# Stage 2 of a twelve-stage decoder: expert matrices built in DRAM by indexed writes, then dense products

**Profiler page.** How to read it: one execution, slowest core, us unless ns; L and a number is a source line. 1 busy time by engine, 2 the same in 40 slices (tenths; PEclk the granted TensorE clock), 3 DMA queues, 4 the chain that set the end, 5 groups by cost and what they waited for, 6 DMA issues and landing times.

```text
span 2162.9 us, 34371 instructions
## 1 busy us (share of the span) xinstructions
PE 1952.3 (90%) x11639; PEld 1532.2 (71%) x11639; DVE 1098.1 (51%) x2037; ACT 775.9 (36%) x2860; POOL 459.0 (21%) x502
## 2 busy tenths in 40 slices
PE   7999997986988975998999989999979995888998
PEld 6999984554665553655899968889859982555675
DVE  4444545765236755654566644444441018785444
ACT  2222225764126752322555532222222322563222
POOL 0111123114001101111344311111102220211773
PEclk9999997996999998999999999999989996898999
DMA  9000001000010000103000030000035537000333
GB/s 311 4 0 0 0 1 46 2 1 1 0 65 36 1 2 29 36 23 122 34 0 0 0 156 1 0 0 0 1 115 181 188 108 245 2 1 25 96 103 125
DMA packets 38328, 111.41 MB, mean 52 GB/s; under 512 B 7214, under 2 KB 20726, under 8 KB 32118
## 3 DMA queue, kind: packets, MB, share of 16 engines
q1 hardware_dynamic: 31494, 91.54, 12.4%
q0 software_dynamic: 6720, 18.36, 2.6%
HBM read 97.56 MB, written 12.32 MB: 51 GB/s over the span
## 4 chain that ended last, share of the span: by engine, by line
PE 80%; DVE 10%; issue 4%; ACT 4%; DMA 1%; POOL 1%; DVEq 0%; SPq 0%; POOLq 0%; ACTq 0%
PE bank L425 13%; PE bank L479 8%; PE bank L434 6%; PE bank L1424 5%; PE bank L470 4%; PE bank L1580 4%; PE bank L447 4%; PE bank L1593 4%; PE bank L694 3%; PE bank L1933 3%; PE bank L1328 3%; PE bank L1403 3%; PE bank L753 2%; ACT work L878 2%; PE bank L386 2%
## 5 line engine op out<-in xcount | busy, mean ns | idle before, releaser
L379 POOL TENSOR_TENSOR work<-work,small 128x512 f32<-128x512 f32 x98 | 101.9, 1039 | 637.2 <-DVE small L373 637.2
L425 PE MATMUL bank<-work,arena_a 128*128 128x256 f32 x1024 | 231.6, 379 | 2.5 <-issue 1.9
L425 PEld LDWEIGHTS bank<-work,arena_a 128*128 128x128 f32 x1024 | 194.3, 190 | 29.5 <-issue 2.3
L878 ACT ACTIVATE work<-bank,small 128x128 f32<-128x128 f32 x512 | 179.7, 381 | 71.5 <-DVE small L705 71.4
L607 ACT ACTIVATE work<-bank 128x512 f32<-128x512 f32 x96 | 57.3, 597 | 397.8 <-PE bank L470 397.8
L367 ACT ACTIVATE work<-bank,small 128x128 f32<-128x128 f32 x392 | 138.4, 365 | 160.2 <-DVE small L360 160.2
L694 PE MATMUL bank<-ident,work 128*128 128x128 f32 x768 | 110.5, 290 | 25.4 <-ACT work L992 11.3
L705 DVE TENSOR_REDUCE small<-bank 128x8 f32<-128x1024 f32 (+1 forms) x96 | 117.2, 1222 | 25.6 <-PE bank L753 23.1
L479 PE MATMUL bank<-arena_a,work 128*128 128x256 f32 x512 | 127.5, 393 | 1.4 <-ACT work L607 1.4
L694 PEld LDWEIGHTS bank<-ident,work 128*128 128x128 f32 x768 | 90.4, 149 | 50.2 <-ACT work L992 23.7
L434 PE MATMUL bank<-arena_a,work 128*128 128x256 f32 x512 | 121.1, 379 | 0.0
(11 more groups left out here) (354 smaller groups left out, 3843.0 us busy)
## 6 DMA issues: line engine op xcount, KB each, us to landing
arena_a<-in_fc SPq DMA_DIRECT2D x23, 1028.0 KB, 4.9
arena_b<-in_fc SPq DMA_DIRECT2D x8, 1024.0 KB, 13.1
arena_a<-pairs SPq DMA_DIRECT2D x24, 256.0 KB, 5.3
arena_a<-in_w13e SPq DMA_DIRECT2D x4, 1408.0 KB
arena_a<-in_codes SPq DMA_DIRECT2D x8, 384.0 KB, 3.2
arena_a<-in_scales SPq DMA_DIRECT2D x8, 384.0 KB, 3.7
arena_b<-in_w2e SPq DMA_DIRECT2D x2, 1408.0 KB
arena_a<-in_wq SPq DMA_DIRECT2D x4, 512.0 KB, 10.6
```

The source lines that it names most:

```text
L379: pool.tensor_tensor(probs, probs, rsum[:, r, 0:nh].unsqueeze(2).to_broadcast([P, nh, w]), ALU.mult).then_inc(probs_ready.sem, 1)
L425: last = pe.matmul(PJ[n][:, j * nt:(j + 1) * nt], w[:, k, h * P:(h + 1) * P], v[:, k, :], start=(k == 0), stop=(k == DC - 1))
L878: last = act.activation(PRP[u % 2][:, j * P:(j + 1) * P], SCP[u % 2][:, j * P:(j + 1) * P], ACT.Exp, bias=nmaxp[u % 2][:, j:j + 1], scale=1.0,
```

**Timings so far.**

| what | value |
|---|---|
| median of three runs | 2169.33 us |
| profiled execution | 2164.71 us, span 2162.9 us |
| TensorE matmul busy | 1952.3 us, 90% of the span |
| VectorE busy | 1098.1 us, 51% |
| ScalarE busy | 775.9 us, 36% |
| GpSimd busy | 459.0 us, 21% |
| share of TensorE in the chain that ended last | 80% |
| 288 to 332 us (end of stage 0, entry of stage 1) | TensorE busy 33.49 of 44 us, granted clock 0.83 |
| 496 to 527 us (entry of stage 2) | TensorE busy 16.90 of 31 us, clock 0.72 |
| 527 to 641 us (the rounds over the slots) | TensorE busy 107.92 of 114 us, VectorE 30.80, clock 0.96 |

**Reference program.**

```python
def _L0_ffn_ref(x, gate_w, W, atoms, expert_atom_weights, importance, mask_idx):
    TOP_K = 2                                  # 8 experts, 64 atoms, 2048 slots, H = 256
    B, S, H = x.shape
    xt = x.reshape(-1, H)
    logits = jnp.clip(xt @ gate_w.T, -50.0, 50.0)
    top_w, top_idx = jax.lax.top_k(logits, TOP_K)
    rw = jax.nn.softmax(top_w, axis=-1)
    deltas = jax.nn.softmax(expert_atom_weights, axis=-1) @ atoms
    weighted = deltas * jax.nn.sigmoid(importance)
    rows = mask_idx // H
    cols = mask_idx % H
    vals = jnp.einsum('tk,tks->ts', rw, weighted[top_idx])
    xg = xt[:, cols]
    contrib = jax.ops.segment_sum((xg * vals).T, rows, num_segments=H)
    out = xt @ W.T + contrib.T
    return out.reshape(B, S, H)
...
x = x + _L0_attn_ref(_layernorm(x), ...)       # stage 0
x = x + _L0_xattn_ref(_layernorm(x), ctx, ...) # stage 1
x = x + _L0_ffn_ref(_layernorm(x), ...)        # stage 2
x = x + _L1_attn_ref(_layernorm(x), ...)       # stage 3
```

**Patch.** Stage 2 no longer goes over the slots. One product of 16 chunks, with a matrix that says which slot indices are equal (VectorE makes it in the last eight steps of stage 0), gives each slot the sum of the values of all slots that have its index. GpSimd writes these sums in stage 1, by 16 indexed writes of 128 rows of 8 numbers, into a cleared table of 65536x8 in DRAM; the table is loaded back, and GpSimd adds W to it and turns it into eight dense 256x256 matrices. Stage 2 then multiplies each sequence with all eight, and VectorE adds each result to x, times its routing weight. Statistics of x for stage 3 are taken sequence by sequence.

```diff
...
             def step(b, g, last=False):
+                if last and s == 0 and builds:
+                    pe_slot_step(u, g)
...
                 pe.wait_ge(out_done.sem, out_done.at(u))
+                if last and s == 0 and builds:
+                    pe_slot_bank(g)
...
                 dve_probsT(u)
+                if last and s == 0 and builds:
+                    dve_slot_bank(g)
                 if projects:
...
-                if last and s == 0 and 2 in stages and g < 2:
-                    dve_slot_numbers(g)
+                if last and s == 0 and builds:
+                    dve_slot_step(g)
...
+                    act_slot_step(g)
...
             project_qk(1)
+            if s == 1 and builds:
+                pe_slot_values()
             scores(0)
...
+                scatters = s == 1 and builds and 1 <= b <= 4
                 for half in range(2):
                     pool.wait_ge(proj_done.sem, proj_done.at(3 * b + 2))
                     pool.tensor_tensor(KPH[b % 2][:, half, :].rearrange("p (j t) -> p j t", j=4),
                                        KB[:, half, :].unsqueeze(1).to_broadcast([P, 4, P]),
                                        heads4[:, :].unsqueeze(2).to_broadcast([P, 4, P]), ALU.mult).then_inc(kpad_ready.sem, 1)
+                    if scatters:
+                        pool_scatter_slots(4 * b - 4 + half)
+                if scatters:
+                    pool_scatter_slots(4 * b - 2)
                 if b >= 1:
                     spread(b - 1)
+                if scatters:
+                    pool_scatter_slots(4 * b - 1)
+                elif s == 1 and builds and b >= 6:
+                    pool_fold(b - 6)
...
+        def equal_pieces(i):
+            if i < 8:
+                v = arena_b[:, 6656 + 1024 * i:7680 + 1024 * i].bitcast(BF16)
+                return [v[:, 512 * q:512 * (q + 1)] for q in range(4)]
+            at = (i - 8) * DM
+            return [arena_a[:, o + at:o + at + DM].bitcast(BF16) for o in (0, 2048, 4096, 6144)]
+        def dve_equal(i):
+            pieces = equal_pieces(i)
+            if i < 8:
+                whole = arena_b[:, 6656 + 1024 * i:7680 + 1024 * i].bitcast(BF16)
+                dve.tensor_scalar(whole, index_f, index_ownf[:, i:i + 1], None, ALU.is_equal).then_inc(equal_ready, 1)
+            else:
+                for q in range(4):
+                    last = dve.tensor_scalar(pieces[q], index_f[:, 512 * q:512 * (q + 1)], index_ownf[:, i:i + 1], None,
+                                             ALU.is_equal)
+                last.then_inc(equal_ready, 1)
...
+        def dve_slot_step(g):
+            def own():
+                dve.wait_ge(dve_own, V.now())
+            if g == 0:
                 dve.wait_ge(loaded["w2"], 16 * 7)
-                dve.tensor_scalar(rowsi, rowsi, 8, None, ALU.arith_shift_right).then_inc(dve_own, V.up())
-                dve.tensor_scalar(colsi, colsi, DM - 1, None, ALU.bitwise_and).then_inc(dve_own, V.up())
+                dve.tensor_copy(index_f, index_all).then_inc(dve_own, V.up())
+                dve.tensor_copy(index_ownf, index_own).then_inc(dve_own, V.up())
+                dve.tensor_scalar(table_row, index_own, DM - 1, None, ALU.bitwise_and).then_inc(dve_own, V.up())
+                dve.tensor_reduce(em[:, 0:1], eaw, AX, ALU.max, negate=True).then_inc(atoms_by_dve, 1)
+                dve.memset(weight_parts, 0.0).then_inc(dve_own, V.up())
+                own()
+                dve.tensor_scalar(index_own, index_own, 8, None, ALU.arith_shift_right).then_inc(dve_own, V.up())
+                own()
+                dve.scalar_tensor_tensor(table_row, table_row, float(DM), index_own, ALU.mult, ALU.add).then_inc(dve_own, V.up())
+            elif g == 2:
+                dve.wait_ge(atoms_by_act, mix_exps)
+                dve.reciprocal(em[:, 2:3], em[:, 1:2]).then_inc(dve_own, V.up())
+                dve.tensor_scalar(importance, importance, 1.0, None, ALU.add).then_inc(dve_own, V.up())
+                own()
+                dve.tensor_scalar(eaw, eaw, em[:, 2:3], None, ALU.mult).then_inc(atoms_by_dve, 1)
+                dve.reciprocal(importance, importance).then_inc(dve_own, V.up())
+                own()
+            elif g == 5:
+                rest = slot_weights.rearrange("p (i e) -> p i e", i=CH)
+                left = weights_rest.rearrange("p (i e) -> p i e", i=CH)
+                dve.wait_ge(atoms_by_dve, deltas_read)
+                for part in range(3):
+                    to = weight_parts[:, :, 8 * part:8 * part + 8]
+                    if part == 2:
+                        dve.tensor_copy(to, rest).then_inc(atoms_by_dve, 1)
+                        break
+                    dve.tensor_copy(to, rest).then_inc(dve_own, V.up())
+                    own()
+                    dve.tensor_tensor(left, rest, to, ALU.subtract).then_inc(dve_own, V.up())
+                    own()
+                    rest = left
+            dve_equal(g)
+            dve_equal(8 + g)
...
+        def pe_slot_step(u, g):
+            if g == 3:
+                pe.wait_ge(atoms_by_dve, mix_scaled)
+                pe.wait_ge(out_done.sem, out_done.at(u))
+                pe.transpose(OP[0:64, 0:8], eaw, ident[0:8, 0:8]).then_inc(atoms_by_pe, 1)
+            elif g == 4:
+                pe.wait_ge(out_done.sem, out_done.at(u))
+                for i in range(CH):
+                    last = pe.matmul(OP[:, 8 * i:8 * i + 8], atoms[:, i * P:(i + 1) * P], eawT, start=True, stop=True,
+                                     skip_group_check=True)
+                last.then_inc(atoms_by_pe, 1)
...
+        def pe_slot_sums():
+            pe.wait_ge(atoms_by_dve, slot_weights_ready)
+            for i in range(CH):
+                pe.wait_ge(equal_ready, 2 * (i % 8) + 1 + i // 8)
+                for q, piece in enumerate(equal_pieces(i)):
+                    last = pe.matmul(psum[4][32 * q:32 * q + 32, :], weight_parts[:, i, :], piece, start=(i == 0),
+                                     stop=(i == CH - 1), skip_group_check=True)
+            last.then_inc(atoms_by_pe, 1)
+        def act_slot_values():
+            act.wait_ge(atoms_by_pe, slot_sums_ready)
+            act.activation(slot_sums, psum[4][:, :], ACT.Copy).then_inc(atoms_by_act, 1)
+            act.wait_ge(atoms_by_pe, slot_values_ready)
+            act.activation(slot_values, psum[5][:, 0:128], ACT.Copy).then_inc(atoms_by_act, 1)
+        def pe_slot_values():
+            pe.wait_ge(atoms_by_act, slot_sums_copied)
+            for j in range(4):
+                last = pe.matmul(psum[5][:, 32 * j:32 * j + 32], slot_sums[:, j * P:(j + 1) * P], pick, start=True, stop=True,
+                                 skip_group_check=True)
+            last.then_inc(atoms_by_pe, 1)
+        def pool_scatter_slots(n):
+            j, q = divmod(n, 4)
+            i, at = 4 * q + j, 32 * j + 8 * q
+            if n == 0:
+                pool.wait_ge(table_cleared, 16 * 8)
+                pool.wait_ge(atoms_by_act, slot_values_copied)
...
+                pool.wait_ge(slots_scattered, 16 * n)
+            pool.indirect_dma_start(D["table2"], bass.IndirectOffsetOnAxis(table_row[:, i:i + 1], 0),
+                                    slot_values[:, at:at + 8], None).then_inc(slots_scattered, 16)
...
+        def pool_fold(k):
+            pool.wait_ge(table_loaded, 32)
+            pool.tensor_tensor(dense[:, k, :, :], table[:, k, :, :].rearrange("p r e -> p e r"),
+                               WT[:, k, :].unsqueeze(1).to_broadcast([P, 8, DM]), ALU.add).then_inc(table_folded, 1)
...
+        def pe_dense():
+            pe.wait_ge(table_folded, 2)
             for b in range(B):
+                if b == 1:
+                    pe.wait_ge(aux3_ready.sem, aux3_ready.at(1))
+                for p in range(4):
+                    n = 4 * b + p
+                    if n >= 8:
+                        pe.wait_ge(mix_done.sem, mix_done.at(n - 7))
+                    for k in range(DC):
+                        last = pe.matmul(psum[n % 8][:, :], xnT[:, k, b * P:(b + 1) * P],
+                                         dense[:, k, 2 * p:2 * p + 2, :].rearrange("p e r -> p (e r)"),
+                                         start=(k == 0), stop=(k == DC - 1))
+                    last.then_inc(mix_ready.sem, 1)
+        def dve_dense():
             for b in range(B):
+                for p in range(4):
+                    n = 4 * b + p
+                    dve.wait_ge(mix_ready.sem, mix_ready.at(n + 1))
+                    for i in range(2):
+                        e = 2 * p + i
+                        done = dve.scalar_tensor_tensor(x[:, b, :], psum[n % 8][:, DM * i:DM * (i + 1)], coef[:, b, e:e + 1],
+                                                        x[:, b, :], ALU.mult, ALU.add)
+                        if i == 0:
+                            done.then_inc(dve_own, V.up())
```

(209 more changed lines are left out.)

28 lines of the change are left out of this document (5 added, 23 removed).

**Outcome.** Faster: a run takes 2.6% less time than it did.

The changed kernel took 2111.6 us, the median of four runs (2107.42 to 2113.91), against 2168.98 us before: ratio 0.9739, 95% interval 0.9716 to 0.9762. That is 57.4 us less; 48 had been forecast. The profiled execution took 2109.82 us, with a span of 2108.0 us, against 2162.9.

The account below looks back on a forecast made before the run. Stage 2 was taken to be bound by TensorE. Saving 85 us there, less 35 in stage 0 and 2 for slot sums, scatters and folding, gave 48 us: 2120 us, range 2098 to 2142.

Parts of the forecast that it names:

- Dense products at 0.87 us each: Stage 2: 64 float32 products of 128x512 replace the rounds, 55.5 us in all, beginning right behind the routing products.
- VectorE's two dependent additions: Stage 2: additions of about 1 us per bank hide behind TensorE's 1.73 us.
- its 8.61 us operation: Stage 2's routing: a product beside GpSimd's tensor work, which leaves; neighbours of that size take about 0.7 us.
- The saving in stage 2: Stage 3's first rows would come near 558 us instead of 643.85, about 85 us saved.
- The cost in stage 0: VectorE's added work in stage 0's last eight steps, about 35 us, or 20 at the cast's rate.
- VectorE's comparison of every slot index: Stage 0: about 4.8 us a step, of which 2 fit, leaving 2.8 us for each of seven steps.
- the first of the eight: First of stage 0's last eight steps: 5 us more, for casts and clearing.
- the one that splits the weights: Stage 0: 2 us for the weights, besides the 2.8 us of comparison per step.
- Behind the last addition: End of stage 0: 5 us of VectorE's work would be exposed.
- The small products of atoms and mixing weights: Stage 0: 5 us for small products and waits on TensorE.
- Stage 1, forecast 2 us slower: Stage 1: slot sums overlap the norm, scatters and folding have slack on GpSimd; 2 us cost.

**Why the prediction was right, and which terms were off.**

**The main cause.** The change gains 57.4 us (2168.98 to 2111.6) because stage 2 is shorter by 84.8 us, from stage 1's last addition to stage 3's first rows 158.2 before and 73.4 after, and stage 0 gives a third of it back. The largest part, 48 us, is the form of the computation. The 32 gather-and-scatter rounds took 105 us, TensorE-bound at 3.24 us each, and 64 dense float32 products take 57.2. Both ends were shown by runs: the kernel before with 16 of its 32 rounds left out took 2120.12 us, 48.8 less (49.4 in stage 2 itself); the changed kernel with half of each dense product left out took 2088.47 us, 23.1 less. In stage 2 itself that was 17.6 us, where VectorE then had no idle time left. The other 37 us of stage 2 rest on the trace alone: 13.4 of them are the preparation of the slot values at its entry, 7.9 a slow routing operation, and the rest the splitting of x, the turning of the coefficients, and the statistics at its end.

**Dense products at 0.87 us each, 55.5 us in all: right.** The trace has 57.2, the first few at the half clock. They begin right behind the routing products, as forecast. VectorE's two dependent additions take 1.00 us per bank against TensorE's 1.73 and hide, as forecast.

**The routing would lose its 8.61 us operation because GpSimd no longer works beside it: right.** Before, that product of two operands in SBUF ran from 513.98 to 522.59 us, and two operations of GpSimd from 513.95 to 522.04. After, with GpSimd idle, it took 0.69. In the kernel before with half of its rounds left out, the slow one was a different operation of the same size (7.16 us, to 524.99), again the one that met GpSimd's work (516.36 to 524.44). Both ended 0.55 us after GpSimd's second operation. The Trainium skill says the same ("GPSIMD Engine Reference", Specifications): GpSimd shares its SBUF interfaces with VectorE and contends with operations that have two SBUF inputs. The traces agree, with 8.61 and 7.16 us beside GpSimd against 0.69 alone.

**The saving in stage 2, forecast 85 us: 84.8.** Its steps came out too. The dense products began 12.5 us after stage 1's last addition (forecast about 13), and stage 3's first rows came 3.7 us after their end (forecast 3.5).

**The cost in stage 0, forecast 35 us, measured 28: the terms were mis-sized in both directions, and that they partly cancelled was luck.** Stage 1's first rows came at 331.95 us before and at 360.19 after. The forecast also named 20 us, should the comparison run at the rate of a cast. It did, but the small products cost 10 us more than their price.

- VectorE's comparison of every slot index with one number per partition was priced like a 2048-column subtraction of two operands that took 2.29 us; so 4.8 us a step. It ran at nearly twice that rate: 1.3 us for 2048 columns (1.7 where it began beside GpSimd), and 1.6 to 1.7 for the four quarters, about 3.0 to 3.4 a step. The cast of 2048 columns, 1.22 us in the trace before, was the right neighbour: one tensor input, in SBUF, a result in SBUF. The Trainium skill ("VectorE: DVE Perf Modes", "The perf-mode tier table") gives 1227 ns for a float32 `tensor_scalar` of 2048 and 2293 ns for `tensor_tensor`. The traces agree: 1.22 us for the cast and 1.28 for the comparison, 2.29 for the subtraction of two tensors. Two ordinary steps of stage 0 grew by 1.25 us each instead of the 2.8 forecast, the first of the eight by 4.3 instead of 7.8, the one that splits the weights by 2.6 instead of 4.8, and the last by 1.2 instead of 2.8. With the comparisons left out the ordinary steps fell back to 9.35 us, and the stretch from the first step to stage 1's first rows shrank by 17.2 us, 3.1 of which are a last step that ran at a higher clock than in the change.
- Behind the last addition 5 us were priced as exposed; it was 2.4. The comparisons there took 4.3 us, beside GpSimd, but an operation on the masks behind them took 0.43 us in place of 2.32.
- The small products of atoms and mixing weights, with their waits, were priced at 5 us. They cost 15.0, in two steps, which kept their length when the comparisons were left out. The step that holds the products grew by 10.4 us: 1.6 of waiting, 6.3 for the products, and 2.5 because the clock fell to 1.2 GHz and the projections behind took 6.1 us in place of 3.6. With one product in place of sixteen the step fell from 19.8 to 11.5 us and the clock stayed at 2.4 GHz. The step before it grew by 4.6 us, 2.5 of them TensorE waiting for VectorE to scale the weights, and 1.8 clock.

**Stage 1, forecast 2 us slower for the slot sums, the indexed writes and the folding of the table, was 2.5 us faster.** The slot sums (64 products of 128x512 in bf16, four column groups side by side) were 4.2 us of work and done at 357.2 us, 3 us before stage 1's first rows; the 16 indexed writes took 1.0 us each on GpSimd and 2.1 to land, in idle time. In its first 42 us TensorE was granted a mean clock of 0.88, where it was 0.77 before. That goes with the gain; no run separates it.

**What the forecast left out.** After stage 3's first rows the change is 59.1 us ahead in the trace, at the end only 54.9. Stage 3 takes 160.4 us in place of 155.5, at a mean clock of 0.59 in its second 20 us, where it was 0.86 before. With three products put into TensorE's idle time at its entry it took 157.8, and the kernel 2107.28 us. But without that filling it took 158.1 in the changed kernel with the comparisons left out, and 157.6 in the one with half of each dense product; and 159.4 in the kernel before with half of its rounds, whose stage 3 is untouched. So the loss goes with the clock, the idle gap is not shown to be its cause, and what sets it stays open.

The sum in the traces: 84.8 - 28.2 + 2.5 - 4.2 = 54.9 us, the difference of the spans.

**What to carry to other kernels.**

When the indices and values of a sparse step are known before its activations, building the dense operand beside other stages can be worth several times what the building costs, but only if the engine that builds has room: here TensorE left VectorE 2 us free per step, and what the comparisons took above that was paid in full. Price an operation by a row with the same number of inputs in the same memory, not only the same size. Sixteen small products in the middle of a dense stretch cost their own 6.3 us and then 2.5 us of clock for what followed. Putting them where TensorE waits anyway looks better, but no run tried it.

**What was unexpected in the hardware.**

- Sixteen float32 products of 64 rows and 8 columns took 6.26 us, 0.39 us each, and the granted clock fell during them; behind one such product, after the same wait of 1.58 us, it did not fall. A wait of 2.48 us in the step before them was followed by the half clock (projections 5.4 us in place of 3.6), while one of 2.39 us, in the last step but one, was not.
- Four column groups of 32 ran 64 bf16 products of 512 columns in 3.64 us when nothing interrupted them (run without comparisons), 0.057 us each; one such product across all columns takes 0.22 us at full clock, by the same trace's mask products (two in 0.43).
- Stage 3, whose own code is the same in all these kernels but for the filling at its entry, took 153.4 us (one small product), 155.5 (before), 157.8 (filled gap) and 160.4 (the change). By the granted clock of its first 40 us, 4, 15, 14 and 24 of them ran at the half clock. The order is nearly that of the clock; a difference of a few microseconds in an untouched stage says little of a change.
- The changed kernel with one small product took 2096 to 2099 us in two of its executions, at a mean clock of 0.955, and 2114 to 2115 in the other two, at 0.943 to 0.946. So one execution of a kernel can differ from the next by more than several of the terms above.
